# The last 53 source nodes of a graph kernel: both halves of their messages in one matmul

## The edit

The last tile has 53 nodes, so 75 of its 128 partitions hold nothing. The change puts the upper part of those 53 nodes at partitions 0 to 52 and the lower part at partitions 64 to 116 of one and the same matrix, and copies the last tile's counts to partitions 64 to 116 too. The last tile then takes one matmul in a chunk instead of two. A DMA from SBUF to SBUF makes the copy of the counts when the layers begin; both widening engines wait for it before the first use. VectorE first clears the matrix of the last tile, so that the unused partitions are zero.

```diff
+        assert T == 4 * (G - 1) + 1 and last <= TWIN and TWIN + last <= P
...
         def low_dve(dve, l, g):
             dve.wait_ge(m_cut, G * l + g + 1)
+            if g == G - 1:
+                nc.vector.tensor_tensor(parts[TWIN:TWIN + last, T - 1, 0, :], mP[g % 2][0:last, 0:P],
+                                        high[0:last, g % 2, 0, :], ALU.subtract).then_inc(m_low, 1)
+                return
...
         def top_act(act, l, g):
             act.wait_ge(m_cut, G * l + g + 1)
+            if g == G - 1:
+                nc.scalar.copy(parts[0:last, T - 1, 0, :], high[0:last, g % 2, 0, :]).then_inc(m_top, 1)
+                return
...
+        def twin_here(engine, l, c, j):
+            if isinstance(l, int) and l == 0 and c == 0 and j == fives - 1:
+                engine.wait_ge(twin_in, 16)
+
         def widen_act(act, l, c, js):
             for j in js:
+                twin_here(act, l, c, j)
                 act.wait_ge(wide_used, five_of(l, c, j) + 1)
...
-                for k in range(2):
+                for k in range(2 if t < T - 1 else 1):
                     mm = nc.tensor.matmul(aP[c % 2][:, 0:W], parts[:, t, k, :], wide[:, slot_of(c, j), t % FIVE, :],
-                                          start=(t == 0 and k == 0), stop=(t == T - 1 and k == 1))
+                                          start=(t == 0 and k == 0), stop=(t == T - 1))
...
             @block.sync
             def _(sp):
+                if not one_by_one:
+                    sp.dma_start(counts[TWIN:TWIN + last, T - 1, :], counts[0:last, T - 1, :]).then_inc(twin_in, 16)
                 folds_sp(sp)
...
             def _(dve):
                 dve.sem_inc(x_new, S)
+                nc.vector.memset(parts[:, T - 1, 0, :].bitcast(F32), 0.0)
```

More of the change, by code:

```diff
@@ L25 @@
 RING = 7
+TWIN = 64
 TOP_BITS = -4096
@@ L1381, in layers @@
         fold_in = sem("fold_in")
+        twin_in = sem("twin_in")
         m_ready = sem("m_ready")
@@ L1480, in widen_dve @@
             for j in js:
+                twin_here(dve, l, c, j)
                 dve.wait_ge(wide_used, five_of(l, c, j) + 1)
```

## The program it belongs to

```python
h = jnp.maximum(_layernorm(x), 0.0)          # x: 3125 x 128, after the first layer
v = h
for l in range(4):
    m = v @ weight[l]
    agg = jax.ops.segment_sum(m[src], dst, num_segments=n_nodes)
    v = _gru_cell(agg, v, w_ih, w_hh, b_ih, b_hh)
return x + (v + h)
```

## Baseline

| | before |
|---|---|
| time, median of 3 | 1091.78 us |
| the profiled execution's own time | 1091.7 us |
| its span in the trace | 1089.9 us |
| TensorE matmuls busy | 712.6 us (65%) |
| VectorE busy | 665.4 us (61%) |
| ScalarE busy | 657.4 us (60%) |
| GpSimd busy | 441.3 us (40%) |
| segment-sum matmuls (1400) busy | 300.4 us |
| TensorE idle just before them | 1.0 us |

### One profiled run, no edit

The page is one execution under the profiler, slowest core; times in us unless marked ns, Lnnn a source line. Parts: engine busy times, 40 slices in busy tenths (PEclk is TensorE's granted clock), DMA queues, the critical chain, the costliest instruction groups (busy, mean ns, idle before and its releaser), DMA issues. The chain is left out here.

```text
span 1089.9 us, 13203 instructions
## 1 busy us (share of the span) xinstructions
PE 712.6 (65%) x2492; PEld 411.7 (38%) x2492; DVE 665.4 (61%) x1774; ACT 657.4 (60%) x1484; POOL 441.3 (40%) x462
## 2 busy tenths in 40 slices
PE   1344444444444444544523779999999999999993
PEld 1010000000100100100112467787778777877771
DVE  8877777777777777777742752346235633563324
ACT  5966666666666666666622676566556655665531
POOL 2777777777777777777726200000000000000002
PEclk9965555555565555555556879999999999999997
DMA  6333333333333333333316500000000000000015
GB/s 181 92 108 101 100 107 101 101 108 99 108 101 100 109 99 101 108 100 100 109 51 170 159 13 1 1 0 8 0 0 0 7 0 0 0 8 1 0 30 149
DMA packets 58275, 74.47 MB, mean 68 GB/s; under 512 B 11178, under 2 KB 36107, under 8 KB 58249
## 3 DMA queue, kind: packets, MB, share of 16 engines
q1 hardware_dynamic: 37628, 41.90, 11.8%
q0 software_dynamic: 14176, 29.06, 10.2%
q10 hardware_dynamic: 6444, 3.20, 1.1%
HBM read 39.61 MB, written 34.52 MB: 68 GB/s over the span
## 5 line engine op out<-in xcount | busy, mean ns | idle before, releaser
L381 POOL DMA_INDIRECT rows<-h_rows,idx x416 | 402.1, 967 | 144.1 <-issue 120.4
L532 PE MATMUL countP<-hot_cnt,hot_src 128*128 128x500 bf16 x416 | 206.5, 599 | 291.6 <-DVE hot_cnt L744 289.4
L1502 PE MATMUL aP<-wide,parts 128*128 128x448 f32 x1400 | 300.4, 373 | 1.0 <-ACT parts L1452 0.5
L1502 PEld LDWEIGHTS aP<-wide,parts 128*128 128x128 f32 x1400 | 263.8, 189 | 31.4 <-issue 7.4
L755 DVE SCALAR_TENSOR_TENSOR xs_run<-xs_run,now,rows 128x128 f32<-128x128 f32 x415 | 141.4, 341 | 115.0 <-ACT rows L477 114.5
L532 PEld LDWEIGHTS countP<-hot_cnt,hot_src 128*128 128x128 bf16 x416 | 27.2, 109 | 479.7 <-DVE hot_cnt L744 223.7
L1738 POOL TENSOR_TENSOR counts<-counts 128x512 f32<-128x512 f32 x5 | 6.7, 1365 | 465.0 <-DMA counts<-x_rows 465.0
L1476 ACT CAST wide<-counts 128x1344 fp32r<-128x1344 uint8 x140 | 173.2, 1309 | 2.7 <-PEq L1657 2.7
L744 DVE TENSOR_SCALAR hot_cnt<-iota_count,now 128x500 bf16<-128x500 f16 x416 | 145.3, 370 | 0.0
L765 DVE TENSOR_TENSOR counts<-countP,counts 128x500 f32 x208 | 140.2, 674 | 7.1 <-PE countP L532 0.2
L477 ACT ACTIVATE rows<-rows,w_now 128x128 f32<-128x128 f32 x416 | 132.4, 389 | 6.7 <-DMA rows<-h_rows,idx 6.7
(11 more groups left out here) (192 smaller groups left out, 651.6 us busy)
## 6 DMA issues: line engine op xcount, KB each, us to landing
run_rows<-xs_run SPq DMA_DIRECT2D x104, 256.0 KB, 2.0
rows<-h_rows,idx POOLq DMA_INDIRECT x416, 2.5
xs_run<-in_x_dram SPq DMA_DIRECT2D x6, 256.0 KB, 4.6
h_rows<-xs_run SPq DMA_DIRECT2D x6, 256.0 KB
h<-h_rows SPq DMA_DIRECT2D x6, 256.0 KB, 4.1
xr<-in_x_dram SPq DMA_DIRECT2D x6, 256.0 KB, 3.1
x_rows<-xr ACTq DMA_DIRECT2D x6, 256.0 KB, 3.0
h_rows<-h ACTq DMA_DIRECT2D x6, 256.0 KB, 2.9
```

The lines of the kernel that those rows point to most:

```text
L381: pool.indirect_dma_start(out=rows[:, b, j, :], out_offset=None, in_=h1_dram, in_offset=bass.IndirectOffsetOnAxis(ap=idx[:, b, j:j + 1], a ...
L532: mm = nc.tensor.matmul(countP[v][:, 0:TW], hot_src[:, u % 2, 2 * v + j, :], hot_cnt[:, 2 * v + j, :], start=(j == 0), stop=(j == 1))
L1502: mm = nc.tensor.matmul(aP[c % 2][:, 0:W], parts[:, t, k, :], wide[:, slot_of(c, j), t % FIVE, :], start=(t == 0 and k == 0), stop=(t == T ...
```

## Forecast, written ahead of the run

The prediction took TensorE to set the time in the four layers, through its segment-sum and cell matmuls. It summed 1091.78 - 5.7 (matmuls removed) + 0.1 (clearing) = 1086.2 us, range 1084.8 to 1087.8.

## Timing with the edit

The kernel now needs 0.66% less time.

The change made the kernel faster: 1084.58 us (median of 6 runs, 1084.11 to 1086.0) against 1091.6 us for the kernel before on the same chip (6 runs). The ratio is 0.9934, with a 95% interval of 0.9921 to 0.9948.

The account below looks back on a forecast made before the run.

Parts of the forecast that it names:

- 28 x 0.203 = 5.7 us: In the four layers: one matmul of 0.203 us fewer in each of 28 chunks, all of it reaching the end.
- The second term: Clearing of 128x128 on VectorE ahead of its first widening: estimated 0.1 to 0.3 us, partly hidden; 0.1 in the sum.
- over 4 us to spare: Copy of the counts, issued about 630.72 us, expected to land well before its first use, the fifth widening, at 638.33 us.
- a load of 192 KB: The load formerly issued at 630.72 us, in the copy's place; its 2.4 us to landing served as the copy's guide.
- the way to a slower end: Copy lands some 16 us after issue, ScalarE and VectorE stand at the fifth widening: 8 us, end 1094 us; slower 0.03.
- The waits at the layers' ends: At the ends of the four layers: waits hang on the cell's own chain and should keep their length.

## Looking back

### Why the prediction came out 1.6 us too high

The main cause of the gain was forecast. TensorE sets the time of the four layers, and the change takes one matmul of 0.203 us out of each of 28 chunks: 5.7 of the 7.0 us. With the lower part of the last 53 nodes simply left out, no second copy of the counts and no new layout, the kernel was 6.7 us faster than before (1083.72 us against 1090.41); with a 50th matmul of zeros put back into the changed kernel it took 1091.09 us against 1090.41 us before, so the whole gain had gone. The number of matmuls is the cause, and the new layout only makes one of them needless.

The forecast was 1086.2 us and the time 1084.58 us. Of these 1.6 us, 0.2 us are the time before, which was 1091.78 us when the forecast was made and 1091.6 us over six runs; the other 1.4 us are gain that the forecast lacked.

The step that failed is the sum "28 x 0.203 = 5.7 us": it let the matmuls that stay keep their times. Call the segment-sum matmuls between two other groups of matmuls, mostly GRU cells, a train. The sum took the price of a matmul from two stretches, 50 in 10.13 us and 70 in 14.19 us, and held it for the price of all. The next chunk in the same view of the kernel before took 10.33 us for the same 50, and was not used. Before the change the trains ran at 0.203 and 0.207 us a matmul in turn, and 10 of the 24 trains that end chunks 1 to 6 of the four layers ran at the longer rate; after it 1 of 24 did. Nine trains that gain 0.2 us each are 1.8 us, which the sum lacked. A mean price over both rates would not have mended it: 28 x 0.205 is 5.7 us too. It is the length of a train that does it: of the 20 trains that lie between two cells, those of 50 matmuls alternated in the old and the new layout; of 49, all but one ran at the shorter rate in either layout; of 48 all did, and of 51 all but two; with 45 and 55 they alternated again.

The balance between the first and the last segment-sum matmul, in the two profiles: -5.7 us for the matmuls left out and -1.8 us for the rate; against that, the first 30 matmuls took 8.42 us and not 7.82, +0.6 us, because TensorE's granted clock rose from its 1.2 GHz level to 2.4 GHz later among them, at 642.6 us and not at 641.5 (matmuls started 373 ns apart before the rise and 203 ns behind it). The sum is -6.9 us, as measured (420.0 to 413.1). No run shows the late rise as a cost of the change: in the kernel with copy and clearing and 48 matmuls the clock rose at 641.0 us, and the starts of the first 30 matmuls spanned 7.1 us, in the change 8.4 and before it 7.8. Two short trains of 30 at the head of a layer also went over to the longer rate, 0.12 us each, but a wait for operands follows them that became shorter by as much (0.83 to 0.72 us, and 0.88 to 0.76 us).

The second term, +0.1 us for the clearing, was of the right size in itself: 0.17 us on VectorE. Nothing behind it was later for it: VectorE's first cut of the messages began 1.14 us after ScalarE's first widening in both profiles (632.04 and 630.90 us before, 631.88 and 630.74 us after).

The claim that the copy of the counts had over 4 us to spare was wrong, and the end did not suffer by it. The prediction priced the copy by a load of 192 KB that took 2.4 us. ScalarE and VectorE could go on at 640.09 us, 9.5 us after the copy's issue, and had stood 1.8 us for it. By size alone the copy should have been the shorter of the two; its bytes moved at 10 to 31 GB/s in nearly all slices, where most of that load passed in a burst of up to 272 GB/s. In the packets' records 53 packets of 3144 bytes start one behind the other, most of them 0.12 us apart, from 631.91 to 639.59 us, and the last 8 of the load's 128 packets, one in sixteen, start only behind them. The Trainium skill, on its page "DMA: Bandwidth & Descriptors", in the section "Why a DMA increments its semaphore by 16 and not by 1", has a rule for this: a transfer goes to the largest number of engines, up to 16, that divides the outer size of its source and of its destination. Up to 16, 53 has no divisor but 1, so by that rule the copy goes to one engine; the trace agrees, with those 0.12 us between packets and with the sixteenth of the load that came behind them. The end did not move because the copied counts belong to the last five tiles of a chunk: their widening was over at 641.4 us (640.09 + 1.31), TensorE's first weight load for them started at 648.46 us, and it waited for the sums' operands 0.7 us in all, against 1.0 us before the change. So the copy landed late as in the way to a slower end that the prediction named, but 9.5 us after its issue and not the 16 us that were to cost 8 us.

The waits at the layers' ends kept their length, as forecast: TensorE waited for the cell 1.4 us at most in either profile.

### What to carry to other kernels

Where one engine is busy nearly all the time, as TensorE is in these layers, work taken out of it can come through in full, and here it did; but do not take it for granted that the work that stays keeps its times. A train of matmuls between two other groups had two rates here, and one matmul less moved 9 of 24 trains from one to the other: that was a quarter of the gain. Look at several neighbouring stretches, since one of them need not stand for all; where short trains alternate in the chain of waits, one matmul more or less is worth trying by itself. Do not price a copy by another one of as many bytes when its rows are cut differently; a row count with many divisors, or an issue long before the use, may keep it out of the way, but neither was tried here.

### What the runs showed of the hardware

The two rates were not expected. With a weight load of 188 ns for each matmul of 448 columns at a granted clock of 1.00 (2.4 GHz), matmuls start 202.7 or 206.7 ns apart on average, and a train holds its rate from the third or fourth matmul to the end. In the eight kernels traced, a layer has five trains of one chunk's length in a row, each between two cells. Where the length is a multiple of five (45, 50, 55), one at the shorter rate was always followed by one at the longer, and that by one at the shorter again. With 48, 49 and 51, each was followed by one at the shorter rate; the only trains at the longer rate, none to two in a kernel, were the first of the five in a layer. The accumulator and the slots of the ring do not decide: the train of chunk 2 uses the same ones in every layer, and before the change it took 10.13 us in the first layer (at 664.89 us) and 10.32 us in the second (at 772.89 us). The Trainium skill's page "TensorE: Matmul & The Clock Gate", under "Wait — 56ns, not 53.3ns?", puts back-to-back matmuls at the columns over 2.4 GHz plus about 2.5 ns. By that an estimate for 448 columns is 189 ns; both measured rates are longer, and the measurement decides.

What in the chip makes the two rates is open: the runs show that the length decides and the layout does not, not by which mechanism a train begins at one rate or the other. Nor was it tried whether other cells between the trains, or another column count, keep the rule of five.
